# Projection and routing as one sliced stage, with a region of all tokens for every expert

## What was changed

The two stages become one, unrolled in Python, with no loop on the engines. VectorE works in steps; in one full step it adds the residual of one slice, takes its moments with `bn_stats` and `bn_aggr`, normalises the slice before straight into `rows`, picks the experts of a slice three steps back and places one four steps back. TensorE reads `rows` in place of loaded copies and ranks slice by slice, with a running count for each expert carried on VectorE. Expert e owns rows from e * (4096 + 128) in one larger `sorted` tensor, so a slot needs no totals; GpSimd scatters a slice's four tiles in its own step. SyncE then writes one tile of zero rows behind each expert's last token, at a row it reads from a tile, and the expert stage reads the first row of each of its 40 tiles in the same way before the load. Of the padding ahead of time one store of 8 tiles is left (behind the eight regions), and one `sorted` serves both blocks.

```diff
--- before.py
+++ after.py
@@ -251,17 +251,16 @@
             sp.dma_start(s["w1"][:, part, :], d["L0_ffn_w1"][part]).then_inc(rest_loaded, 16)
             sp.dma_start(s["w2"][:, part, :, :],
                          d["L0_ffn_w2"][part].rearrange("(k c) d -> c k d", c=P)).then_inc(rest_loaded, 16)
-        elif part < E + len(padded):
-            copy, i = padded[part - E]
-            sp.dma_start(tiles_of(copy)[:, i:i + NT // 4, :], padding[:, 0:NT // 4, :]).then_inc(zeroed, 16)
-        elif part < E + len(padded) + 4:
-            f = part - E - len(padded)
+        elif part == E:
+            sp.dma_start(tiles_of(xs[E * (TOK + P):, :]), padding[:]).then_inc(zeroed, 16)
+        elif part <= E + 4:
+            f = part - E - 1
             at = slice(f * LORA, (f + 1) * LORA)
             sp.dma_start(s["B_lora"][at, f, :], d[a + "B_lora"][f]).then_inc(rest_loaded, 16)
     def wait_rest(sp):
         sp.wait_ge(rest_loaded, 16 * (len(rest) + 2 * E + 4))
-        sp.wait_ge(zeroed, 16 * len(padded))
+        sp.wait_ge(zeroed, 16)
     with nc.Block() as block:
         @block.sync
...
+def project_phase(nc, ps, s, x_all, z_all, rows, expert, first_row, xs):
...
             @block.sync
...
             def _(sp):
...
+                sp.wait_ge(pads_ready, 1)
+                for e in range(E):
+                    row = sp.value_load(pad_row[0:1, e:e + 1], min_val=0, max_val=E * (TOK + P) - P)
+                    sp.dma_start(xs[ds(row, P), :], s["padding"][:, 0, :]).then_inc(padded, 16)
+                sp.wait_ge(padded, 16 * E)
...
             @block.tensor
             def _(pe):
...
+                def rank(j):
+                    hot = one_hot[j % 2][:].rearrange("p t e -> p (t e)")
+                    pe.wait_ge(one_hot_ready, j + 1)
+                    t.matmul(psR[j % 2], s["below"][:], hot, start=True, stop=False)
+                    for back in range(1, ST + 1):
+                        last = t.matmul(psR[j % 2][:, back * E:], s["ones"][:], hot[:, 0:(ST + 1 - back) * E],
+                                        start=False, stop=(back == ST))
+                    last.then_inc(ranked, 1)
+                for k in range(SL + 5):
+                    if 1 <= k <= SL:
+                        project(k - 1)
+                    if k < SL:
+                        turn_y(k)
+                    if 4 <= k < SL + 4:
+                        gate(k - 4)
+                    if 3 <= k < SL + 3:
+                        turn_h(k - 3)
+                    if 5 <= k:
+                        rank(k - 5)
...
             @block.vector
             def _(vec):
...
+                def add(j):
+                    vec.wait_ge(projected, j + 1)
+                    if j >= 3:
+                        vec.wait_ge(halved, j - 2)
+                        vec.wait_ge(normed, j - 2)
+                    v.tensor_tensor(x1[j % 3][:], z_all[:, tiles_in(j), :], psP[j % 2].rearrange("p (t c) -> p t c", c=P),
+                                    ALU.add).then_inc(x1_ready, 1)
+                def halve(j):
+                    v.scalar_tensor_tensor(x_all[:, tiles_in(j), :], x1[j % 3][:], 0.5, x_all[:, tiles_in(j), :],
+                                           ALU.mult, ALU.add).then_inc(halved, 1)
+                def moments_of(j):
+                    vec.wait_ge(x1_ready, j + 1)
+                    for q in range(ST):
+                        done = steps.mark(v.bn_stats(stats[:, q, :], x1[j % 3][:, q, :]))
+                    return done
+                def gather_moments(j, done):
+                    if j >= 2:
+                        vec.wait_ge(normed, j - 1)
+                    for q in range(ST):
+                        vec.wait_ge(vector_step, done - ST + 1 + q)
+                        last = steps.mark(v.bn_aggr(moments[j % 2][:, q, :], stats[:, q, :]))
+                    return last
+                def variance(j, done):
+                    vec.wait_ge(vector_step, done)
+                    if j >= 2:
+                        vec.wait_ge(rstd_ready, j - 1)
+                    v.tensor_scalar(var[j % 2][:], moments[j % 2][:, :, 1], EPS, None, ALU.add).then_inc(var_ready, 1)
+                def norm(j):
+                    vec.wait_ge(rstd_ready, j + 1)
+                    vec.wait_ge(y_turned, j + 1)
+                    for q in range(ST):
+                        last = v.tensor_scalar(rows[:, j * ST + q, 0:P], x1[j % 3][:, q, :], moments[j % 2][:, q, 0:1],
+                                               rstd[j % 2][:, q:q + 1],
+                                               ALU.subtract, ALU.mult)
+                    last.then_inc(normed, 1)
+                def logits(j):
+                    vec.wait_ge(gated, j + 1)
+                    return steps.mark(v.tensor_tensor(logit[:], psL[j % 2].rearrange("p (t e) -> p t e", e=E),
+                                                      s["gate_b"][:].unsqueeze(1).broadcast_to([P, ST, E]), ALU.add))
+                def greatest(done):
+                    vec.wait_ge(vector_step, done)
+                    return steps.mark(v.tensor_reduce(best[:], logit[:], AX_X, ALU.max))
+                def equals(done):
+                    vec.wait_ge(vector_step, done)
...
+                def numbers(done):
+                    vec.wait_ge(vector_step, done)
+                    return steps.mark(v.tensor_tensor(equal[:], equal[:], indices, ALU.mult))
+                def first(done):
...
+                def choose(j, done):
+                    vec.wait_ge(vector_step, done)
+                    if j >= 2:
+                        vec.wait_ge(ranked, j - 1)
+                    v.tensor_tensor(one_hot[j % 2][:, 0:ST, :], indices, wide(best[:]), ALU.is_equal).then_inc(one_hot_ready, 1)
+                def places(j):
+                    vec.wait_ge(ranked, j + 1)
+                    if j == 0:
+                        vec.wait_ge(vector_step, run_set)
+                    else:
+                        vec.wait_ge(ranks_read, j)
+                    r = psR[j % 2]
+                    added = steps.mark(v.tensor_tensor(place[:], r[:, 0:ST * E].rearrange("p (t e) -> p t e", e=E),
+                                                       run[j % 2][:].unsqueeze(1).broadcast_to([P, ST, E]), ALU.add))
+                    v.tensor_tensor(run[1 - j % 2][:], run[j % 2][:], r[:, ST * E:], ALU.add).then_inc(ranks_read, 1)
+                    return added
+                def own_places(j, done):
+                    vec.wait_ge(vector_step, done)
+                    return steps.mark(v.tensor_tensor(place[:], place[:], one_hot[j % 2][:, 0:ST, :], ALU.mult))
+                def slots(j, done):
+                    vec.wait_ge(vector_step, done)
+                    return steps.mark(v.tensor_reduce(slot_f[:], place[:], AX_X, ALU.add))
+                def whole(j, done):
+                    vec.wait_ge(vector_step, done)
+                    v.tensor_copy(slot[:, tiles_in(j)], slot_f[:]).then_inc(placed, 1)
+                for k in range(1, SL + 5):
+                    a, n, l, p = k - 1, k - 2, k - 4, k - 5
+                    adds, norms, picks, puts = a < SL, 0 <= n < SL, 0 <= l < SL, 0 <= p
+                    if adds:
+                        add(a)
+                    if picks:
+                        pick = logits(l)
+                    if adds:
+                        moment = moments_of(a)
+                    if picks:
+                        pick = greatest(pick)
+                    if puts:
+                        put = places(p)
+                    if adds:
+                        moment = gather_moments(a, moment)
+                    if puts:
+                        put = own_places(p, put)
+                    if picks:
+                        pick = equals(pick)
+                    if puts:
+                        put = slots(p, put)
+                    if adds:
+                        variance(a, moment)
+                        halve(a)
+                    if picks:
+                        pick = numbers(pick)
+                    if puts:
+                        whole(p, put)
+                    if norms:
+                        norm(n)
+                    if picks:
+                        pick = first(pick)
+                        choose(l, pick)
+                counted = run[SL % 2]
+                vec.wait_ge(ranks_read, SL)
+                v.tensor_copy(pad_row[:], counted[:]).then_inc(pads_ready, 1)
+                done = steps.mark(v.tensor_tensor(total[:], counted[:], base[:], ALU.subtract))
+                vec.wait_ge(vector_step, done)
+                done = steps.mark(v.tensor_tensor(above[:], total[:].unsqueeze(2).broadcast_to([P, E, NT]),
+                                                  edge[:].unsqueeze(1).broadcast_to([P, E, NT]), ALU.is_gt))
+                vec.wait_ge(vector_step, done)
+                done = steps.mark(v.tensor_reduce(tiles[:], above[:], AX_X, ALU.add))
```

(123 more changed lines are left out.)

134 lines of the change are left out of this document (25 added, 109 removed).

## The computation

```python
def _moe_mlp(x, gate_w, gate_b, w1, w2):          # E = 8 experts, D = 128, HID = 512
    xf = x.reshape(b * n, d)
    logits = xf @ gate_w + gate_b
    one_hot = jax.nn.one_hot(jnp.argmax(logits, axis=-1), E, dtype=xf.dtype)
    h = jax.nn.gelu(jnp.einsum('td,edh->teh', xf, w1), approximate=True)
    y = jnp.einsum('teh,ehd->ted', h, w2)
    out = jnp.einsum('te,ted->td', one_hot, y)
...
# _ffn_ref
x = x + _msa(_layernorm(x, ln1_w, ln1_b), w_qkv, w_proj)
x = x + _moe_mlp(_layernorm(x, ln2_w, ln2_b), gate_w, gate_b, w1, w2)
...
# reference
x = x + 0.5 * _L0_ffn_ref(_layernorm(x, axis=-1), ...)
x = x + _L0_attn_ref(_layernorm(x, axis=-1), ...)
x = x + 0.5 * _L0_ffn_ref(_layernorm(x, axis=-1), ...)
```

## The kernel as it stood

| what | value |
|---|---|
| median of three runs | 1660.53 us (1655.16 to 1661.25) |
| the profiled execution's own time | 1658.94 us |
| its span in the trace | 1657.1 us |
| PE / DVE / ACT / POOL busy | 76% / 68% / 53% / 43% |
| mean granted TensorE clock | 0.861 of full speed |

### One profiled run, no edit

How to read it: one execution, slowest core, us unless ns; L and a number is a source line. 1 busy time by engine, 2 the same in 40 slices (tenths; PEclk the granted TensorE clock), 3 DMA queues, 4 the chain that set the end, 5 groups by cost and what they waited for, 6 DMA issues and landing times. The chain is left out here.

```text
span 1657.1 us, 39131 instructions
## 1 busy us (share of the span) xinstructions
PE 1257.0 (76%) x12568; PEld 695.4 (42%) x12569; DVE 1119.1 (68%) x1466; ACT 886.2 (53%) x1796; POOL 709.8 (43%) x833
## 2 busy tenths in 40 slices
PE   4479999999954099158788736499999999760593
PEld 2234444444443099125445423244444444360593
DVE  8588888888455033648788759688888888162132
ACT  3338888888821054224334214188888888530351
POOL 5523333333333656246576635423333333335462
PEclk9869999999975599579899858699999999865797
DMA  3422344431021121100000003412111111021123
GB/s 110 168 48 58 100 100 109 100 83 46 15 70 38 49 59 52 51 1 3 4 3 2 3 1 135 120 41 54 46 46 52 52 46 34 20 83 35 49 69 115
DMA packets 105591, 94.01 MB, mean 57 GB/s; under 512 B 16665, under 2 KB 77820, under 8 KB 105488
## 3 DMA queue, kind: packets, MB, share of 16 engines
q1 hardware_dynamic: 96656, 82.10, 17.8%
q0 software_dynamic: 4608, 8.44, 1.6%
q10 hardware_dynamic: 4224, 2.10, 0.4%
HBM read 50.56 MB, written 33.63 MB: 51 GB/s over the span
## 5 line engine op out<-in xcount | busy, mean ns | idle before, releaser
L796 DVE TENSOR_REDUCE maxima<-ps 128x2 f32<-128x1024 f32 x512 | 624.1, 1226 | 89.1 <-PE ps L625 84.3
L778 ACT ACTIVATE probs<-ps 128x512 f32<-128x512 f32 x1024 | 553.4, 593 | 88.4 <-PE ps L652 70.2
L625 PE MATMUL ps<-k_stack,q_stack 62*128 62x512 f32 x1024 | 386.9, 477 | 35.5 <-DMA k_stack<-k_split 24.3
L652 PE MATMUL ps<-q_stack,k_stack 64*128 64x512 f32 x1024 | 390.7, 460 | 0.3
L662 PE MATMUL ps<-probs,v_stack 128*32 128x256 f32 x4096 | 328.4, 393 | 1.1 <-ACT probs L778 1.0
L591 POOL TENSOR_TENSOR inv<-o_rows,minus_one 128x16 f32<-128x16 f32 x64 | 186.2, 2909 | 237.5 <-ACT o_rows L759 237.5
L625 PEld LDWEIGHTS ps<-k_stack,q_stack 62*128 62x128 f32 x1024 | 158.1, 193 | 229.3 <-issue 116.3
L652 PEld LDWEIGHTS ps<-q_stack,k_stack 64*128 64x128 f32 x1024 | 159.6, 186 | 16.9 <-issue 7.3
L662 PEld LDWEIGHTS ps<-probs,v_stack 128*32 128x32 f32 x4096 | 81.0, 108 | 172.4 <-issue 112.9
L1145 DVE COPY w_now<-w 128x512 f32 x80 | 34.3, 428 | 148.6 <-issue 124.2
L1126 ACT ACTIVATE xT<-ps,ln_b,ln_w 128x128 f32<-128x128 f32 x80 | 36.5, 458 | 160.8 <-PE ps L1097 160.8
(11 more groups left out here) (217 smaller groups left out, 1782.5 us busy)
## 6 DMA issues: line engine op xcount, KB each, us to landing
q_stack<-q_split SPq DMA_DIRECT2D x256, 64.0 KB
k_stack<-k_split SPq DMA_DIRECT2D x512, 32.0 KB
q_split<-q_parts SPq DMA_DIRECT2D x16, 512.0 KB, 2.8
k_split<-k_parts SPq DMA_DIRECT2D x16, 512.0 KB, 3.6
sorted<-padding SPq DMA_DIRECT2D x10, 516.0 KB, 4.7
xt<-sorted SPq DMA_DIRECT2D x80, 64.5 KB, 1.8
w<-in_L_ffn_w SPq DMA_DIRECT2D x16, 256.0 KB, 3.1
y_in<-rows SPq DMA_DIRECT2D x16, 256.0 KB, 2.8
```

What stands on the lines that cost most here:

```text
L625: mm = t.matmul(psS[:, h, :], qs[g][score_rows(h), h // 2, u * P:(u + 1) * P], ks[g][score_rows(h), h // 2, :], start=True, stop=True)
L652: t.matmul(ring("e", u, n), ks[g][half(h), h // 2, u * P:(u + 1) * P], qs[g][half(h), h // 2, :], start=True, stop=True).then_inc(e_ready, 1)
L778: a.activation(probs[u % 2][:, h, :], ring("e", u, n), ACT.Exp, scale=float(DK) ** -0.5).then_inc(e_read, 1)
L796: v.tensor_reduce(maxima[i][:, :, pair, u:u + 1], psS[:, 2 * pair:2 * pair + 2, :], AX_X, ALU.max, negate=True).then_inc(s_read, 1)
```

## Timing with the edit

Faster: a run takes 2.9% less time than it did.

The changed kernel takes 1609.26 us (median of four runs, 1607.14 to 1613.92); the kernel before took 1659.3 us beside it. The ratio is 0.9705, with a 95% interval of 0.9675 to 0.9736: faster, by 50 us. The profiled execution took 1610.69 us, its span is 1608.9 us.

A forecast was written before the change was run, and what follows sets the result against it. The prediction took three stages in a row, the last GpSimd's 32 indirect DMAs alone, to bound the kernel. Overlapping them gains about 31 us in each of two blocks: 1660.5 - 62 = 1598 us, range 1576 to 1622 us.

The forecast's parts named there:

- those issues, some 40 us of them in a row: GpSimd's 32 indirect DMAs per block, last of three stages in a row; some 40 us, to start while later slices are projected.
- The start of the scatters: GpSimd's first scatter in the first block: about 29 us after the first residual add at 468, near 497 us.
- The first slices: Two slices of scatters follow VectorE at 7 us each, waits included, ending at 511 us.
- the price of a full step: VectorE's 26 operations in a full step of the merged stage: about 6.5 us with gaps.
- the sum: First block: first scatter near 497, two slices to 511, six more to 541 against 572.5 before; about 31 us gained per block.
- GpSimd at its own pace for the last six slices: Six slices of scatters at 5.05 us each, 30 us, so the last issue ends at 541 us in the first block.
- The end of the stage: After the last scatter's issue: landing and barrier stay, some 5 us; other small work costs perhaps 1 us.
- Some 5 us: The scatters' landing and the barrier behind it, at the end of the stage, stay as before.
- perhaps 1 us: Zero tiles, last table of first rows and SyncE's register reads, beside the scatter or ahead of the loads.
- the two terms: The last six slices at 5.05 us each, and the stage's end at some 5 us plus perhaps 1 us.
- the forecast 62: Gain of the whole kernel in us: about 31 us in each of two blocks.
- The rival that stayed away: VectorE's small operations, five per step in 12 steps, slow to 0.97 us: about 1694 us; slower by over 0.5%: chance 0.03.

## Review

### Why the prediction was right, and where it fell short

**The main cause.** The kernel is 50 us faster because GpSimd's 32 indirect DMAs in each of the two blocks no longer wait for all tokens to be ranked. With all scatters put back behind the last slot, and nothing else changed, it took 1652.4 us: 43 of the 50 us were gone. The prediction had said that those issues, some 40 us of them in a row, bound the stage and would start while later slices were still projected. That held. Rows that no longer pass through DMA and the vanished ranking stage are the rest: 7 us, 0.4% of the kernel's time, with the late scatters. In the traces this rest is 17 of the 54.8 us that the two stages gained; the stretches outside, which took 5 us longer than before in the trace with the late scatters and 7 in that of the changed kernel, hide part of it.

**The start of the scatters: near, but partly by luck.** It was forecast for 497 us by adding up VectorE's steps, and came at 495.14. The first slices follow at 7.2 and 6.3 us (495.14, 502.33 and 508.62), forecast as 7 each. The order was as forecast: slot 0 was ready at 487.7 us, and its scatters waited for the power of slice 5. But the price of a full step, 6.5 us of VectorE's operations, was wrong. They overlap: four `bn_stats` of 0.28 us take 0.87 together, four `bn_aggr` of 0.15 take 0.36. With TensorE's granted clock at 1.00, its level of 2.4 GHz, a full step took 4.54 us. From 486.4 us on the granted clock was 0.50, its level of 1.2 GHz, and the steps took 6.53 and 7.15 us. TensorE was busy for all of them and VectorE for 4.66 and 4.67 us, so the matmuls set this pace, on which the sum had no term. Of the single prices, 0.2 us for an operation of 128 columns was too low: `bn_stats` took 0.28 and the scaling 0.34 us.

**GpSimd at its own pace for the last six slices: the step that missed.** The sum took 5.05 us for each slice and the last issue's end at 541; it came at 542.87, though the last six slices had started 2.4 us sooner than in the sum. GpSimd waited 4.42 us for a slot in this block and 4.37 us in the other. VectorE was late with the slot because TensorE's signals reached it 3.0 to 7.0 us after the recorded ends of the matmuls, beside 16 unbroken scatters. With the scatters behind the last slot they were on time, and with the same rows stored by plain DMAs from SyncE, in bursts of four, too. With a power of 1 us on GpSimd ahead of each of slices 3, 4 and 5 they were on time as well, though 12 scatters ran beside these steps of TensorE; with a memset of 0.1 us ahead of each of slices 2 to 7 instead VectorE waited up to 12.91 us. So the lateness goes with indirect DMAs issued without a pause: the three kernels that issue so beside TensorE's steps (the changed one, the one with memsets, and one with the zero rows' stores split over two queues) have it in both blocks, the four others in neither. The pauses also lower the rate, from four scatters in 5.05 us to four in 6.1 to 6.2, and no run parts the length of the run from the rate, nor indirect DMAs from plain ones issued as densely. By which path TensorE's signals are held back, these runs don't show. Nor does the loading of code explain it: between 505 and 535 us the trace has no DMA packets but the scatters'. All of this is read from executions under the profiler, and the kernels' times, within their noise, neither confirm nor refute it for executions without the profiler. The granted clock of TensorE is 0.50, its level of 1.2 GHz, from 486.4 us to the end of the stage, and it is the same level at the end of the stage in the kernel with late scatters, so a step of the clock between its two levels doesn't explain it.

The Trainium skill, on the page "SBUF — State Buffer", section "SBUF: two separate sides", says that DMAs and the compute engines reach SBUF by ports that can't contend, and that TensorE never waits for another engine there. The run with plain stores agrees: 12 of them between 510.18 and 521.52 us, beside TensorE's last steps, and no wait for a rank over 2.5 us. The lateness beside indirect DMAs, 3 to 7 us, would speak against it only if SBUF were its path, and that stays open.

**The end of the stage: a term too small.** "Some 5 us" of landing and barrier stayed by the sum, after 5.22 and 4.87 us in the kernel before, with "perhaps 1 us" for the zero rows and the reading of rows. It was 7.49 and 7.15 us. In the first block three things make the difference of 2.3. The last scatter's signal came 2.0 us behind its issue's end, beside eight stores of zero rows, and 1.3 before; GpSimd's drain of 2.67 us follows it in both kernels. The zero rows' last signal is at 548.66, 0.9 us behind the end of that drain (547.75). And SyncE reads the first row from its table ahead of the first load, some 0.5 us. The late signals are behind the first two: they put off the last count, on which the stores hang, so that these ran from 537.22, beside the last scatters, for 10.2 us. With the late signals gone the stores ran from 525.61, and the end was 5.73 and 5.71 us. Splitting the stores over two queues while they still lay beside the last scatters gained nothing, 8.28 us: the scatters' signal then came 3.9 us behind the issue. What mattered is when the stores are issued, not how long their chain is. On such rows the Trainium skill, "Perfetto Trace Analysis", section "DMA Instruction — SWDGE (GPSIMD)", says that an indirect DMA's recorded end is the end of making its descriptors and not of moving the data. The trace agrees: the last scatter ends at 542.87 by its record and signals at 544.88.

**What the two terms come to.** With three pauses the first scatter to the first load is 52.6 us in place of 55.0. Each pause puts the next scatter off by about 1.0 us (2.2 to 2.3 us from start to start in place of 1.27), so without lateness and without pauses it would be about 49.6 us, an estimate from these rows: some 5.5 us less in each block, 11 in all. That this is also the 11 us by which 1598 fell short of 1609 is chance, since the scatters started earlier than forecast and time was lost outside. In the traces the kernel gained 48 us of the forecast 62: 7 of the missing 14 are in the stages and 7 outside.

**What moved outside.** The stages gained 54.8 us and the whole execution 48.2 in these two traces, so some 7 us were lost elsewhere. The recurrence between the blocks takes 314.57 us in the profiled execution, where it took 310.69, and the second block up to its projection 460.40, where it took 457.58, with no line of theirs changed. Six further traces of changed kernels have 312.5 to 315.3 and 461.1 to 462.8 us; of the kernel before there is one trace alone. What makes these 6.7 us stays open.

**The rival that stayed away.** It said that VectorE's small operations would be stretched from 0.17 to 0.97 us beside GpSimd's work, and the kernel would end near 1694 us (its 17 us are the loss in one block, 34 in both). The operation with 0.97 us had run beside an elementwise operation of GpSimd. The changed kernel has no such large operation on GpSimd in this stage any more. Beside its scatters and small powers nothing of the kind is to be seen: the 16 casts that make the slots took 0.159 to 0.349 us, median 0.166, and the 16 variances 0.158 to 0.369.

### What to carry to other kernels

A queue of issues that nothing else covers, here 32 indirect DMAs at 1.26 us, is worth restructuring the data for: a layout that wastes room (a full region for each expert) took away the dependence on the totals, so the queue could start before the last slot was known: at 495.14 us, where with all scatters behind the last slot it started at 520.49. Sum such a change up to the last signal of every chain that hangs on the end of the overlapped work, the small ones too (here eight stores that wait for a final count). A step that two engines share costs what the slower of them needs, and which one that is can change with TensorE's granted clock: price it at both levels. And where indirect DMAs overlap with a tight exchange between TensorE and VectorE, compare the semaphore's update with the recorded end of the matmul: if it is late, break the run of issues, and measure again. Here three breaks shortened the way from the first scatter to the experts' first load by 2.6 and 2.3 us in the trace, and the kernel's time by nothing that can be told from noise.

### What the runs showed of the hardware

- Beside an unbroken run of GpSimd's indirect DMAs (128 rows of 516 bytes each, one every 1.26 us) TensorE's semaphore updates came 3.0, 5.5 and 7.0 us after the recorded ends of small matmuls; VectorE's waits reached 12.91 us in one kernel. Ahead of that run, with GpSimd's pauses between bursts, and beside bursts of four plain DMAs from SyncE they were on time.
- A power of 1.04 us on GpSimd ahead of four scatters ended it, a memset of 0.1 us didn't.
- A full step of the sliced stage took 4.54 us at a granted clock of 1.00, where VectorE was busy throughout, and 7.15 us at 0.50, where TensorE was.
- GpSimd's drain at the end of the stage took 2.67 us behind the last scatter's signal. That signal came 1.2 to 1.6 us behind the last issue's end with no stores beside it, 2.0 and 2.4 us with stores from one queue and 3.9 and 3.8 us with stores from two.
- Stores of 66 KB whose row is read from a tile follow each other on SyncE by 1.1 to 1.3 us (eight in 8.99 and in 10.19 us). The experts' loads, which read their row in the same way, still kept the pace: 40 loads in 75.64 us, where they took 74.95 us before.
